# Row statistics on GpSimd, row sums on VectorE, and the first loads split over two queues, in a two-layer graph kernel

**Profile.** How to read it: one execution, slowest core, us unless ns; L and a number is a source line. 1 busy time by engine, 2 the same in 40 slices (tenths; PEclk the granted TensorE clock), 3 DMA queues, 4 the chain that set the end, 5 groups by cost and what they waited for, 6 DMA issues and landing times.

```text
span 92.6 us, 1514 instructions; the slowest of 8 cores (91.8 to 92.6 us)
## 1 busy us (share of the span) xinstructions
PE 72.7 (79%) x390; PEld 37.4 (40%) x390; DVE 66.6 (72%) x129; ACT 62.4 (67%) x88; POOL 37.2 (40%) x61
## 2 busy tenths in 40 slices
PE   1994648593999999999999999999999999900000
PEld 0331224231555555555555454545555444800000
DVE  2325777697999999998989889999135165485843
ACT  2408399499999999999999499975044394570300
POOL 1030522303203031888888881599600002628030
PEclk9999999999999999999999999999999999996555
DMA  0999999999999999999940000000000000030331
GB/s 11 154 220 261 326 282 344 330 345 330 358 313 340 322 361 310 329 333 321 278 61 7 0 4 0 0 7 0 7 4 4 7 4 0 7 117 7 113 113 28
DMA packets 5251, 14.72 MB, mean 159 GB/s; under 512 B 592, under 2 KB 1360, under 8 KB 5104
## 3 DMA queue, kind: packets, MB, share of 16 engines
q1 hardware_dynamic: 5232, 14.52, 50.5%
HBM read 13.66 MB, written 0.85 MB: 157 GB/s over the span
## 4 chain that ended last, share of the span: by engine, by line
issue 24%; POOL 24%; DVE 23%; PE 10%; ACT 7%; DMA 7%; SPq 2%; DVEq 1%; POOLq 1%; ACTq 0%
POOL rstd L331 11%; DVE bn L348 9%; DMA x<-x_own 7%; POOL w_hi L235 4%; POOL var_eps L328 4%; PE psum L458 3%; POOL w_lo L238 3%; PE psum L462 3%; PE psum L459 3%; DVE nmr L336 3%; DVE bn L420 3%; DVE x_own L415 3%; ACT sign L266 2%; POOL w_raw L232 2%; DVE mv L355 2%
## 5 line engine op out<-in xcount | busy, mean ns | idle before, releaser
L458 PE MATMUL psum<-a_hi,h_hi 128*128 128x416 f16 x104 | 35.2, 339 | 4.3 <-DVE a_lo L362 1.6
L459 PE MATMUL psum<-a_lo,h_hi 128*128 128x416 f16 x104 | 35.2, 339 | 0.0
L462 PE MATMUL psum<-a_hi,h_lo 128*128 128x416 f16 x104 | 21.9, 339 | 2.5 <-DVE h_lo L371 2.4
L328 POOL TENSOR_SCALAR var_eps<-mv 128x2 f32<-128x2 f32 (+1 forms) x19 | 3.7, 193 | 46.9 <-DVE mv L355 29.5
L275 ACT ACTIVATE psum<-x,nmr,rstd 128x512 f32<-128x512 f32 x26 | 19.3, 771 | 3.5 <-DVE nmr L336 3.5
L371 DVE SCALAR_TENSOR_TENSOR h_lo<-psum,h_hi 128x1024 f16<-128x1024 f32 (+1 forms) x15 | 16.2, 1082 | 0.7 <-issue 0.7
L348 DVE BATCH_NORM_STATS2 bn<-x 128x6 f32<-128x512 f32 x25 | 16.1, 681 | 0.2 <-DMA x<-x_own 0.2
L458 PEld LDWEIGHTS psum<-a_hi,h_hi 128*128 128x128 f16 x104 | 10.1, 97 | 14.9 <-issue 7.4
L296 ACT ACTIVATE a_hi<-adjT 128x832 f16<-128x832 f32 (+1 forms) x15 | 11.9, 795 | 5.0 <-DMA adjT<-adjT_own 5.0
L462 PEld LDWEIGHTS psum<-a_hi,h_lo 128*128 128x128 f16 x104 | 9.9, 97 | 11.6 <-issue 4.2
L362 DVE SCALAR_TENSOR_TENSOR a_lo<-adjT,a_hi 128x832 f16<-128x832 f32 (+1 forms) x15 | 13.6, 904 | 1.3 <-ACT a_hi L296 1.3
(11 more groups left out here) (37 smaller groups left out, 51.3 us busy)
## 6 DMA issues: line engine op xcount, KB each, us to landing
x<-x_own SPq DMA_DIRECT2D x11, 512.0 KB, 14.8
adjT<-adjT_own SPq DMA_DIRECT2D x11, 416.0 KB, 17.3
w_raw<-w SPq DMA_DIRECT2D x1, 1024.0 KB, 20.3
adjT<-adjT_own SPq DMA_DIRECT2D x4, 208.0 KB, 6.6
x<-x_own SPq DMA_DIRECT2D x3, 256.0 KB, 6.1
out<-rows_out SPq DMA_DIRECT2D x3, 256.0 KB, 2.0
x<-x_own SPq DMA_DIRECT2D x2, 128.0 KB, 2.5
bias<-b SPq DMA_DIRECT2D x1, 256.0 KB, 18.9
```

Source lines behind the costliest of these rows:

```text
L458: nc.tensor.matmul(g_acc[c], hi, a_hi[:, t % RING, :], start=(t == 0), stop=False)
L459: nc.tensor.matmul(g_acc[c], hi, a_lo[:, t % RING, :], start=False, stop=False)
L462: return nc.tensor.matmul(g_acc[c], h_lo[:, t % RING, c * P:(c + 1) * P], a_hi[:, t % RING, :], start=False, stop=(t == T - 1))
```

**Timings so far.**

| | before |
|---|---|
| timed runs, median (lowest to highest) | 94.26 us (94.21 to 94.45) |
| the profiled execution's own time | 93.83 us |
| its span (slowest core; all cores) | 92.6 us (91.8 to 92.6) |
| busy: PE, DVE, ACT, POOL | 72.7, 66.6, 62.4, 37.2 us |
| mean granted TensorE clock, slowest core | 0.953 |

**Task.**

```python
# x (3327, 512), adj (3327, 3327), about 1% of it non-zero, weight (512, 512), bias (512)
def _layernorm(x, axis=-1, eps=1e-05):
    m = jnp.mean(x, axis=axis, keepdims=True)
    v = jnp.var(x, axis=axis, keepdims=True)
    return (x - m) / jnp.sqrt(v + eps)

h = jnp.maximum(_layernorm(x, axis=-1), 0.0)
x = x + (adj @ (h @ weight) + bias)
h = jnp.maximum(_layernorm(x, axis=-1), 0.0)
x = x + _L1_gnn_ref(h, adj, pairs, Wq, bq, Wk, bk)
# _L1_gnn_ref: softmax over scores masked by (1 - adj).astype(bool), which masks
# every entry of adj but an exact 1; the diagonal's score is 1e-7. Its factor is
# multiplied with h. With no exact 1 in adj, that factor is the identity.
```

**Patch.** For every step and block, GpSimd now makes var + eps, the negated mean, rstd and nmr; the last block of 32 rows needs no nmr. H_SCALE is folded into GpSimd's variance operation by a factor H_SCALE^-2, so that h comes out scaled and the separate operations for tile 0 go. The row sums h2 + x1 of blocks 0 to 2 are all on VectorE, block 0's after block 1's variance, blocks 1 and 2's after the last variance. The count sum moves ahead of the last block's final operations. x tile 0's second half and adjacency tiles 0 to 2 are loaded from ScalarE's queue; tile 0's statistics are one operation over both halves.

```diff
--- before.py
+++ after.py
@@ -128,11 +128,10 @@
         bn6 = sb("bn6", [P, SETS, 2, 6], F32)
         mv = sb("mv", [P, SETS, 2], F32)
         var_eps = sb("var_eps", [P, SETS], F32)
+        minus_mean = sb("minus_mean", [P, SETS], F32)
         rstd = sb("rstd", [P, SETS], F32)
         minus_half = sb("minus_half", [P, max(n for _, n in STEPS)], F32)
         nmr = sb("nmr", [P, SETS], F32)
-        first_scale = sb("first_scale", [P, 1], F32)
-        first_shift = sb("first_shift", [P, 1], F32)
         zeros = sb("zeros", [P, D], F16)
         sign = sb("sign", [P, 4, R], BF16)
         ones_seen = sb("ones_seen", [P, len(CHUNKS)], F32)
@@ -155,7 +154,7 @@
             cols, bank = HALVES[half]
             return psum[0:rows, bank, cols]
 
-        first_x_in = [sem(f"first_x_in{half}") for half in range(len(HALF_COLS))]
+        first_x_in = sem("first_x_in")
         x_in = [None] + [sem(f"x_in{g}") for g in range(1, len(LOADS))]
         assert LOADS[0] == (0, 1)
         adj_in = [sem(f"adj_in{g}") for g in range(len(LOADS))]
@@ -166,10 +165,10 @@
         spread_done = sem("spread_done")
         var_done = sem("var_done")
         eps_added = sem("eps_added")
+        mean_turned = sem("mean_turned")
         rstd_done = sem("rstd_done")
         half_made = sem("half_made")
         stat_done = sem("stat_done")
-        first_scaled = sem("first_scaled")
         h_made = sem("h_made")
         h_hi_made = sem("h_hi_made")
         h_lo_made = sem("h_lo_made")
@@ -195,20 +194,20 @@
             first, n = LOADS[g]
             nc.sync.dma_start(x[:, first:first + n, :], dram["x_own"][:, first:first + n, :]).then_inc(x_in[g], 16)
 
-        def load_adj(g):
+        def load_first_x(engine, half):
+            cols = HALF_COLS[half]
+            engine.dma_start(x[:, 0, cols], dram["x_own"][:, 0, cols]).then_inc(first_x_in, 16)
+
+        def load_adj(g, engine=nc.sync):
             first, n = LOADS[g]
-            nc.sync.dma_start(adjT[:, first:first + n, :], dram["adjT_own"][:, first:first + n, :]
-                              ).then_inc(adj_in[g], 16)
+            engine.dma_start(adjT[:, first:first + n, :], dram["adjT_own"][:, first:first + n, :]
+                             ).then_inc(adj_in[g], 16)
 
         def sync_loads(sp):
-            for half, cols in enumerate(HALF_COLS):
-                sp.dma_start(x[:, 0, cols], dram["x_own"][:, 0, cols]).then_inc(first_x_in[half], 16)
-            load_adj(0)
+            load_first_x(sp, 0)
             load_x(1)
             load_x(2)
-            load_adj(1)
             load_x(3)
-            load_adj(2)
             load_x(4)
             load_adj(3)
             load_x(5)
@@ -226,6 +225,18 @@
                 sp.wait_ge(rows_made[b], 1)
                 sp.dma_start(dram["out"][first:first + rows, :], rows_out[0:rows, b, :]).then_inc(stored[b], 16)
 
+        def scales(pool, at, n, batch, square):
+            of = slice(at, at + n)
+            pool.wait_ge(var_done, batch + 1)
+            nc.gpsimd.tensor_scalar(var_eps[:, of], mv[:, of, 1], EPS, square, ALU.add, ALU.mult).then_inc(eps_added, 1)
+            nc.gpsimd.tensor_scalar(minus_mean[:, of], mv[:, of, 0], -1.0, 1.0, ALU.mult, ALU.mult
+                                    ).then_inc(mean_turned, 1)
+            pool.wait_ge(eps_added, batch + 1)
+            nc.gpsimd.tensor_tensor(rstd[:, of], var_eps[:, of], minus_half[:, 0:n], ALU.pow).then_inc(rstd_done, 1)
+            pool.wait_ge(mean_turned, batch + 1)
+            pool.wait_ge(rstd_done, batch + 1)
+            nc.gpsimd.tensor_tensor(nmr[:, of], minus_mean[:, of], rstd[:, of], ALU.mult).then_inc(stat_done, 1)
+
         def pool_tiles(pool):
             def split_weight(k):
                 pool.wait_ge(w_in, 16)
@@ -241,7 +252,7 @@
             nc.gpsimd.memset(minus_half[:], -0.5).then_inc(half_made, 1)
             pool.wait_ge(half_made, 1)
             for s, (t, n) in enumerate(STEPS):
-                root(pool, t, n, s)
+                scales(pool, t, n, s, H_SCALE ** -2)
                 if 0 <= s - W_STEP < C:
                     split_weight(s - W_STEP)
             pool.wait_ge(bias_in, 16)
@@ -249,12 +260,15 @@
                 nc.gpsimd.tensor_tensor(x1[:, b, :], x[:, b, :], bias[:], ALU.add).then_inc(bias_added, 1)
 
         def pool_rows(pool):
-            for b in range(len(BLOCKS)):
-                root(pool, T + b, 1, len(STEPS) + b)
-                if b > 0 and b < LAST:
-                    pool.wait_ge(h2_made, b)
-                    nc.gpsimd.tensor_tensor(rows_out[:, b - 1, :], h2[:, b - 1, :], x1[:, b - 1, :], ALU.add
-                                            ).then_inc(rows_made[b - 1], 1)
+            for b in range(LAST):
+                scales(pool, T + b, 1, len(STEPS) + b, 1.0)
+            at = T + LAST
+            pool.wait_ge(var_done, len(STEPS) + len(BLOCKS))
+            nc.gpsimd.tensor_scalar(var_eps[:, at:at + 1], mv[:, at:at + 1, 1], EPS, 1.0, ALU.add, ALU.mult
+                                    ).then_inc(eps_added, 1)
+            pool.wait_ge(eps_added, len(STEPS) + len(BLOCKS))
+            nc.gpsimd.tensor_tensor(rstd[:, at:at + 1], var_eps[:, at:at + 1], minus_half[:, 0:1], ALU.pow
+                                    ).then_inc(rstd_done, 1)
 
         act_counts = [0]
 
@@ -284,7 +298,7 @@
                 ring_free(t, n)
                 act.wait_ge(h_made, t + n)
                 bank, slot = C + t % H_RING, t % RING
-                nc.scalar.activation(h_hi[:, slot:slot + n, :], psum[:, bank:bank + n, :], ACT.Copy, scale=H_SCALE
+                nc.scalar.activation(h_hi[:, slot:slot + n, :], psum[:, bank:bank + n, :], ACT.Copy
                                      ).then_inc(h_hi_made, 1)
 
             def adj_high(s):
@@ -296,12 +310,15 @@
                 nc.scalar.activation(a_hi[:, slot:slot + n, :], adjT[:, t:t + n, :], ACT.Copy,
                                      scale=ADJ_SCALE).then_inc(a_hi_made, 1)
 
+            load_first_x(act, 1)
+            for g in range(3):
+                load_adj(g, act)
             act.wait_ge(constants, 1)
             nc.scalar.activation(sign[:, 0, 0:1], ones[:], ACT.Copy)
             adj_high(0)
-            act.wait_ge(first_scaled, 2)
-            nc.scalar.activation(h_hi[:, 0, :], x[:, 0, :], ACT.Relu, bias=first_shift[:],
-                                 scale=first_scale[:]).then_inc(h_hi_made, 1)
+            act.wait_ge(stat_done, 1)
+            nc.scalar.activation(h_hi[:, 0, :], x[:, 0, :], ACT.Relu, bias=nmr[:, 0:1],
+                                 scale=rstd[:, 0:1]).then_inc(h_hi_made, 1)
             make_h(0)
             for s, (t, n) in enumerate(STEPS):
                 if s > 0:
@@ -323,36 +340,19 @@
                 nc.scalar.activation(h2[:, b, :], x1[:, b, :], ACT.Relu, bias=nmr[:, T + b:T + b + 1],
                                      scale=rstd[:, T + b:T + b + 1]).then_inc(h2_made, 1)
 
-        def root(pool, at, n, batch):
-            pool.wait_ge(var_done, batch + 1)
-            nc.gpsimd.tensor_scalar(var_eps[:, at:at + n], mv[:, at:at + n, 1], EPS, 1.0, ALU.add, ALU.mult
-                                    ).then_inc(eps_added, 1)
-            pool.wait_ge(eps_added, batch + 1)
-            nc.gpsimd.tensor_tensor(rstd[:, at:at + n], var_eps[:, at:at + n], minus_half[:, 0:n], ALU.pow
-                                    ).then_inc(rstd_done, 1)
-
-        def shift(dve, at, n, batch):
-            dve.wait_ge(rstd_done, batch + 1)
-            nc.vector.scalar_tensor_tensor(out=nmr[:, at:at + n], in0=mv[:, at:at + n, 0], scalar=-1.0,
-                                           in1=rstd[:, at:at + n], op0=ALU.mult, op1=ALU.mult).then_inc(stat_done, 1)
-
         def dve_tiles(dve):
             def x_spread(t):
                 if t == 0:
-                    for half, cols in enumerate(HALF_COLS):
-                        dve.wait_ge(first_x_in[half], 16)
-                        ins = nc.vector.bn_stats(bn6[:, t, half, :], x[:, t, cols])
-                    ins.then_inc(spread_done, 1)
-                    return
-                dve.wait_ge(x_in[LOAD_OF[t]], 16)
+                    dve.wait_ge(first_x_in, 16 * len(HALF_COLS))
+                else:
+                    dve.wait_ge(x_in[LOAD_OF[t]], 16)
                 nc.vector.bn_stats(bn6[:, t, 0, :], x[:, t, :]).then_inc(spread_done, 1)
 
             def x_variances(s):
                 first, n = STEPS[s]
                 dve.wait_ge(spread_done, first + n)
                 for k in range(first, first + n):
-                    parts = bn6[:, k, :, :].rearrange("p k n -> p (k n)") if k == 0 else bn6[:, k, 0, :]
-                    ins = nc.vector.bn_aggr(mv[:, k, :], parts)
+                    ins = nc.vector.bn_aggr(mv[:, k, :], bn6[:, k, 0, :])
                 ins.then_inc(var_done, 1)
 
             def adj_low(s):
@@ -368,9 +368,8 @@
                 bank, slot = C + t % H_RING, t % RING
```

(28 more changed lines are left out.)

**After the run.** The kernel now needs 5.5% less time.

| | before | after |
|---|---|---|
| timed runs, median (lowest to highest) | 94.24 us (94.21 to 94.45) | 88.94 us (88.80 to 89.84) |
| ratio, with its 95% interval | | 0.945 (0.939 to 0.952) |
| the profiled execution's own time | 93.83 us | 88.93 us |
| span of the slowest core | 92.6 us | 87.5 us |
| first product add of the last stage starts, slowest core | 74.41 us | 73.98 us |

(94.24 us is the mean of the two middle times of the kernel before, 94.26 us the upper of them.) One of the four executions after took 89.84 us, which makes the interval wide. The last two lines of the table split the span: of 5.1 us, 4.7 are in the last stage and 0.4 ahead of it.

A forecast was written before the change was run, and what follows sets the result against it. TensorE was taken to set the end up to about 72 us, VectorE behind it. From 94.26 us, -4.65 us in the last stage and -0.2 us at the start gave 89.4 us, range 88.5 to 90.9.

The forecast's parts named there:

- the small term: Start of the kernel: ScalarE's 0.73 us wait for nmr should go, loads may go either way; -0.2 us in all.
- The sum for the last stage: Last stage: with nmr on GpSimd, VectorE goes straight on to the next block; -5.7 + 1.2 - 0.15 = -4.65 us.
- 5.7 us of waits and held operations removed: Last stage, VectorE: three waits for rstd and three nmr, 5.9 us of columns, about 5.7 us on the path.
- 1.2 us given back for a row add and a wait: Last stage: row add 0 comes to VectorE (0.69 us) and waits about 0.5 us for ScalarE's h2.
- 0.15 us saved at the end: End of last stage: row adds 1, 2 and count sum (1.6 us) cover the 1.16 us rstd wait; 0.15 us less.
- The strongest way to the other side: In 15 steps GpSimd holds VectorE up 0.4 us each, x tile 2 lands late: 96.5 us; chance of slower 0.03.

**Why the prediction was right, and where the small term hid two.**

**Main cause.** The kernel went from 94.24 to 88.94 us because VectorE no longer stops in the last stage. Before, it waited 1.16, 1.17 and 1.16 us for GpSimd's rstd after each of three blocks, then made nmr in 0.16, 1.14 and 1.14 us, and only then took the next block's product. With the last stage of the change alone the kernel took 89.57 us, 4.9 us less than the 94.45 us of the kernel before in the same session; in the traces the stage shrank from 18.2 to 13.5 us.

**The sum for the last stage.** It was forecast as -4.65 us: 5.7 us of waits and held operations removed, 1.2 us given back for a row add and a wait, and 0.15 us saved at the end. The traces show -4.7 us. The mechanism was as described, but the closeness is in part luck, as two terms were off and cancelled. Up to the last block's variance the stage lost 5.3 us, where the same terms forecast 5.1, although VectorE waited 0.79 us for h2 of block 0 instead of 0.5. Behind it the forecast had two row adds and the count sum cover the wait for the last rstd. They took 1.34 us (1.6 counted) and did not cover it: var + eps and rstd on GpSimd took 0.47 and 0.88 us beside VectorE's row adds instead of 0.19 and 0.55, and VectorE waited another 0.52 us. That part grew by 0.6 us, where 0.45 was counted.

**Which of the two moves did it.** With nmr of the blocks moved and the row sums left on GpSimd the kernel took 90.83 us and the stage lost 3.5 us; with the row sums moved and nmr left, 93.13 us and 1.1 us. So moving nmr gives three quarters of the gain. It takes both the three waits for rstd (3.5 us) and the three nmr (2.4 us) out of VectorE's way, at the price of a wait of 1.93 us for h2 of block 2 that the new order of the row sums avoids. The long nmr of 1.14 us are the second, smaller cause, and either move removes them: without GpSimd's row adds all three took 0.16 us. The waits are the larger of the two.

**The tile stage and the loads.** Here -0.2 us was forecast, and the first product add came 0.4 us earlier on the slowest core and 0.8 us earlier in the median of the cores. The step was right in sign but counted two larger terms as one small one. The first is the split of the loads over two queues, which costs: adding it alone to the kernel with the new last stage moved it from 0.949 to 0.958 of the time before, 0.8 us. In the changed kernel's slowest core adjacency tile 0 was issued at 1.50 instead of 1.98 us and used 1.4 us later, and TensorE's first product moved from 8.6 to 10.0 us (in the median of the cores from 8.2 to 8.9). The second is the tile statistics on GpSimd, which give some 1.2 to 1.4 us back: VectorE does not wait for rstd there either, and between 16 and 25 us TensorE's waits for h_lo, a_lo and h_hi fall from 2.8 to 1.0 us. The forecast named of this only one wait of ScalarE, 0.73 us for nmr of step 4, which was to go because VectorE reaches those statistics earlier. That reason failed: on the slowest core that nmr was ready at 19.01 us instead of 18.43, and the wait went only because ScalarE itself was late.

On the queues, the Trainium skill, "DMA: Bandwidth & Descriptors", section "Issuing engines are not separate DMA queues", says that transfers from several issuing engines run on the same 16 DMA engines and interleave, and that only the time to issue is saved. By that rule the trace agrees in one point: the early issue did not make adjacency tile 0 land earlier, as it took 6.9 us from issue to landing beside the x tiles of the other queue, where it took 5.0 us before. That sharing the DMA engines is the whole cause is not shown, since they were not full all that time (busy share 0.57 from 5 to 6 us on the slowest core after, 0.45 from 4 to 5 us before).

**The strongest way to the other side.** It was that GpSimd's added operations hold VectorE up in every step and that x tile 2 lands late, 96.5 us in all. Of the second half a little happened (on one core x tile 2 was used at 10.28 us, where 9.07 us was the latest before). In the first half the direction was the reverse: VectorE was ahead, with ScalarE's h_hi and a_hi ending most of its idle time, and GpSimd became the late one. With the weight split between its statistics GpSimd made ScalarE wait 1.75 us for nmr of step 12 and TensorE 1.15 us for the last h_lo; with the weight split moved behind the statistics the products ended 1.1 us earlier and the kernel took 88.41 us (0.7 of the 1.1 us went to a wait for GpSimd's bias adds, which that order made late). So part of what the statistics gave was turned into a new wait.

**What stays open.** What the split of the loads costs in the changed kernel itself. With all loads back on one queue that kernel took 88.63, 90.06, 90.15 and 90.27 us; in its trace (90.15 us) seven cores ended their tile stage 0.3 us earlier in the median than the cores of the changed kernel, which has the sign of a cost but less than 0.8 us, and one ended it 1.8 us later. On that core GpSimd had stood 1.97 us before the weight landed, but another stood 1.86 us and was not late, so what delays one core is not shown. A kernel with both the old loads and the late weight split was not run.

**What to carry to other kernels.**

Where one engine passes a small result to another and waits for the answer before its next independent piece of work, the round trip is the cost, here a wait of 1.16 us for two operations of 0.19 and 0.56 us. Let the second engine finish the whole chain and hand it on, and put the first engine's consumers one block later. Then look at the second engine's queue: whatever stands there in order between these small operations, here a weight split of 2.7 to 3.5 us that also had to wait for its own load, can become a wait of the engines behind it.

**What the runs showed of the hardware.**

- In these traces a VectorE operation that reads two SBUF tensors and a GpSimd operation that reads SBUF hold each other up. VectorE's nmr took 1.14 us beside GpSimd's row add and 0.16 us without; VectorE's bn_stats and its product add, which reads one operand from PSUM, took 0.69 and 0.41 us beside the same row add. The wait goes both ways: below, GpSimd's nmr (0.20 us elsewhere) ends with VectorE's a_lo. On GpSimd's side one input is enough: var + eps took 0.47 instead of 0.19 us and ended with VectorE's row add, at 83.26 and 83.21 us.

```profile
52.57 0.60 POOL L238 TENSOR_TENSOR nmr<-minus_mean,rstd 128x2 f32<-128x2 f32 x1
```

```profile
52.11 1.01 DVE L362 SCALAR_TENSOR_TENSOR a_lo<-adjT,a_hi 128x832 f16<-128x832 f32 x1
```

  The Trainium skill, "SBUF — State Buffer", section "SBUF: two separate sides", calls the shared port pair an exclusive lock for the whole instruction, taken on VectorE's side by operations with two SBUF inputs when GpSimd's operation reads SBUF; the rows agree, in both directions.
- TensorE's clock can fall at the start, and not on every core. On the changed kernel's slowest core, idle for 2.03 us between its warm-up and the first product at 10.01 us, the granted clock from 10 to 14 us was 0.57 (near the lower of its two levels, 1.2 of 2.4 GHz), and the first tile's 12 products took 4.0 us. Two cores of the same execution that had been idle there for 2.25 and 2.83 us kept 1.00 in these 4 us, and three that had been idle for only 0.36 to 0.82 us fell to 0.50 to 0.63 from 14 to 16 us, so the idle time alone does not decide it. The slow start cost nothing: the next step's first product still waited 0.38 us for h_hi and came 4.3 us after the first, and 4.3 us also on the core idle for 2.25 us, whose clock stayed at 1.00.

```profile
10.00:14.00 4.00, 3.95 (x12) 1.55 (x12) 3.20 (x8) 2.30 (x4) 2.20 (x9) 0.57 1.02 286
```
